# Dummy transposes in planned early holes of TensorE's queue, and a new planned order of all queues

### What is the reference?

```python
x = L0_attn_x                                            # (32, 256, 128) f32
x = x + 0.5 * _L0_ffn_ref(_layernorm(x), ...)            # layer 0: W_r, W_k, W_v, mu_r, mu_k
x = x + _L0_attn_ref(_layernorm(x), ...)                 # layer 1: one head of 128, S = 256
x = x + 0.5 * _L0_ffn_ref(_layernorm(x), ...)            # layer 2: the same as layer 0
x = x + 0.5 * _L1_ffn_ref(_layernorm(x), ...)            # layer 3: ternary weight, alpha, bias
x = x + _L1_attn_ref(_layernorm(x), ...)                 # 16 heads of 64, W_qkv (128, 3072), W_out (1024, 128)
x = x + 0.5 * _L1_ffn_ref(_layernorm(x), ...)            # the same ternary layer again
return x

def _L1_attn_ref(x, W_qkv, b_qkv, W_out, b_out):
    qkv = (x @ W_qkv + b_qkv).reshape(b, s, 3, H, D)
    q, k, v = (qkv[:, :, 0], qkv[:, :, 1], qkv[:, :, 2])
    k = k + pos_enc[None, :, None, :]
    scores = jnp.einsum('bqhd,bkhd->bhqk', q, k) / sqrt(D)
    out = jnp.einsum('bhqk,bkhd->bqhd', softmax(scores), v)
    return out.reshape(b, s, H * D) @ W_out + b_out

def ternary_quantize(w):                                 # in _L1_ffn_ref
    delta = 0.7 * jnp.mean(jnp.abs(w))
    return jnp.where(w > delta, 1.0, jnp.where(w < -delta, -1.0, 0.0))
```

### What does the change do?

The constants of the scheduler get other values. For the order of all queues this means other start times, hops and ranks; the four 512-column pieces of W_qkv's queries and keys whose low part was made by VectorE for pieces 2 and 3 and by GpSimd for 0 and 1 are now all made by VectorE (pieces 4 and 5, the values, stay on GpSimd). The transpose of the ternary weight and its sum go to bank 3 and no longer to bank 2, with waits in an order that suits this. The scheduler now notes the planned duration of each TensorE step. Wherever its plan leaves TensorE free for over 0.109 us ahead of a step, up to the first "maxima 0" of the second stage, `run_chains` puts `int((hole - 0.109) * 0.409 / 0.11)` transposes of the identity into bank 2 ahead of that step. They write a bank part that nobody reads.

```diff
-STARTS = (0.43, 5.54, 6.28, 9.22)
+STARTS = (0.77, 4.65, 6.38, 8.64)
 FIRST_WEIGHTS, LOADED = 4.3, (8.0, 9.0, 22.0, 18.5, 8.0)
-HOP, CHAIN, PLACED = 0.401, 0.466, 1.108
-LEAD, SLACK = (1.61, 0.25, 0.0, 0.18, 2.66, 0.16, 2.42, 0.02, 0.11), 0.33
-RANK = (-1, -1, 3, 1, 10, 8, -1, 24, 12)
+HOP, CHAIN, PLACED = 0.467, 0.404, 0.503
+LEAD, SLACK = (1.61, 0.25, 0.0, 0.18, 2.33, 0.92, 1.67, 0.02, 0.11), 0.257
+RANK = (-1, -1, 3, 1, 6, 8, -1, 24, -1)
-DVE_PIECES = (2, 3)
+DVE_PIECES = (0, 1, 2, 3)
+WARM_GAP, WARM_SHARE = 0.109, 0.409
...
-        MU_BANK, FR_BANK, FKV_BANK, ATTN0_BANK, TERN_BANK, BQKV_BANK = 2, 6, 3, 3, 2, 3
+        MU_BANK, FR_BANK, FKV_BANK, ATTN0_BANK, TERN_BANK, BQKV_BANK = 2, 6, 3, 3, 3, 3
...
         def tern_w_pe(pe):
-            pe.wait_ge(u["mu_ready"], 3)
+            pe.wait_ge(u["attn0_w_ready"], 2)
             pe.wait_ge(u["tern_w_loaded"], 16 * 2)
...
         def bqkv_pe(pe):
-            pe.wait_ge(u["attn0_w_ready"], 2)
+            pe.wait_ge(u["tern_w_ready"], 1)
...
-                 (BIASES, 0, bqkv_pe): [(ATTN0_W, 0, HOP)], (3, AWAY, "turn"): [(2, END, HOP)]}
+                 (TERN_W, 0, tern_w_pe): [(ATTN0_W, 0, HOP)], (BIASES, 0, bqkv_pe): [(TERN_W, 0, HOP)], (3, AWAY, "turn"): [(2, END, HOP)]}
...
+            if engine == "pe":
+                pe_us.append(us)
...
+        warm = {}
+        at, seen = 0.0, False
+        for k, (begin, s, layer, step) in enumerate(chain_steps["pe"]):
+            seen = seen or (s >= LOOP and step == "maxima 0")
+            if k and not seen and begin - at > WARM_GAP:
+                warm[k] = int((begin - at - WARM_GAP) * WARM_SHARE / 0.11)
+            at = begin + pe_us[k]
+
+        def keep_warm(pe, count):
+
+            if count:
+                pe.wait_ge(u["mu_ready"], 3)
+            for _ in range(count):
+                pe.transpose(banks[MU_BANK][:, 0:P], ident[:, :], ident[:, :])
+
         def run_chains(eng, name, pair_part):
-            for _, s, at, step in chain_steps[name]:
+            for k, (_, s, at, step) in enumerate(chain_steps[name]):
+                if name == "pe":
+                    keep_warm(eng, warm.get(k, 0))
...
             def row_max(t, par):
 
                 if t.n == 0 and par == 0:
-                    eng.wait_ge(u["tern_w_ready"], 1)
+                    eng.wait_ge(u["mu_ready"], 3)
```

More of the change, by code:

```diff
@@ L962, in macaron_kernel @@
         ready = [*STARTS, *LOADED] + [0.0] * len(PARTS)
-        ended, part_end, misc_end = {}, {}, {}
+        ended, part_end, misc_end, pe_us = {}, {}, {}, []
         def passed(s, layer, step):
```

### What did one profiled run look like?

The page is one execution under the profiler, slowest core; times in us unless marked ns, Lnnn a source line. Parts: engine busy times, 40 slices in busy tenths (PEclk is TensorE's granted clock), DMA queues, the critical chain, the costliest instruction groups (busy, mean ns, idle before and its releaser), DMA issues.

```text
span 251.9 us, 6705 instructions; the slowest of 8 cores (247.1 to 251.9 us)
## 1 busy us (share of the span) xinstructions
PE 230.9 (92%) x1741; PEld 215.2 (85%) x1741; DVE 157.2 (62%) x427; ACT 152.1 (60%) x354; POOL 92.3 (37%) x145
## 2 busy tenths in 40 slices
PE   6688794799899999999999999999999999999984
PEld 5576683578789899999999999999999999989973
DVE  4684356435897885688865867666686676563121
ACT  5543762137998677756863876786578776443400
POOL 2562663523574643225422424223352233211002
PEclk9999799559999999999999999999999999999999
DMA  4983000001231321112211112321113211200000
GB/s 117 96 222 125 1 1 0 4 0 42 52 78 43 88 49 39 43 46 68 59 43 46 43 45 60 84 49 46 43 45 85 63 46 42 69 19 3 21 3 21
DMA packets 13771, 12.91 MB, mean 51 GB/s; under 512 B 1646, under 2 KB 13608, under 8 KB 13608
## 3 DMA queue, kind: packets, MB, share of 16 engines
q1 hardware_dynamic: 13588, 12.42, 21.2%
q10 hardware_dynamic: 148, 0.07, 0.1%
HBM read 3.49 MB, written 0.52 MB: 16 GB/s over the span
## 4 chain that ended last, share of the span: by engine, by line
PE 74%; DMA 6%; issue 6%; DVE 5%; ACT 3%; SPq 3%; POOL 1%; DVEq 0%; ACTq 0%; POOLq 0%
PE bank L1096 22%; DMA outputs<-in_L_attn_W_qkv 6%; PE bank L1059 6%; PE bank L1102 6%; PE bank L1080 6%; PE bank L1081 5%; PE bank L1152 3%; PE bank L1041 3%; PE bank L1042 3%; PE bank L1043 3%; PE bank L408 2%; PE bank L546 2%; PE bank L1065 1%; PE bank L1143 1%; PE bank L450 1%
## 5 line engine op out<-in xcount | busy, mean ns | idle before, releaser
L1331 POOL TENSOR_TENSOR qk_parts<-k_sum,qk_parts 64x256 fp32r<-64x256 f32 x64 | 46.9, 734 | 78.9 <-ACT qk_parts L1236 74.1
L1096 PE MATMUL bank<-v,p 128*128 128x96 f32 x512 | 65.5, 273 | 0.3 <-ACT p L1198 0.2
L1096 PEld LDWEIGHTS bank<-v,p 128*128 128x128 f32 x512 | 62.0, 191 | 2.0 <-issue 1.6
L1263 DVE TENSOR_REDUCE nm<-bank 128x2 f32<-128x512 f32 x64 | 44.0, 688 | 23.5 <-PE bank L1059 23.0
L1198 ACT ACTIVATE p<-bank 128x512 f32<-128x512 f32 x64 | 35.3, 595 | 19.9 <-PE bank L1081 19.0
L1302 DVE SCALAR_TENSOR_TENSOR qk_parts<-bank,bqkv,qk_parts 64x256 fp32r<-64x256 f32 x64 | 30.7, 480 | 6.6 <-ACT qk_parts L1244 5.0
L1244 ACT ACTIVATE qk_parts<-bank,bqkv 64x256 fp32r<-64x256 f32 x64 | 30.0, 469 | 7.7 <-PE bank L1043 6.4
L1080 PE MATMUL bank<-qk_parts 128*128 128x256 f32 x128 | 33.5, 294 | 0.2
L1081 PE MATMUL bank<-qk_parts 128*128 128x256 f32 x128 | 32.0, 282 | 0.0
L1059 PE MATMUL bank<-qk_parts 128*128 128x256 f32 x128 | 29.3, 310 | 0.8 <-DVE nm L1263 0.8
L1236 ACT CAST qk_parts<-k_sum 64x256 fp32r<-64x256 f32 x64 | 25.8, 404 | 2.6 <-DVE k_sum L1315 0.8
(11 more groups left out here) (136 smaller groups left out, 410.6 us busy)
## 6 DMA issues: line engine op xcount, KB each, us to landing
qk_parts<-qk_parts SPq DMA_DIRECT2D x64, 128.0 KB, 2.5
outputs<-in_L_attn_W_qkv SPq DMA_DIRECT2D x1, 1536.0 KB, 16.2
qk_parts<-m_rows SPq DMA_DIRECT2D x64, 1.0 KB
wout<-in_L_attn_W_out SPq DMA_DIRECT2D x1, 512.0 KB
out<-x SPq DMA_DIRECT2D x4, 128.0 KB, 1.8
x<-in_x SPq DMA_DIRECT2D x1, 384.0 KB, 5.4
w_raw<-in_L_attn_w_qkv SPq DMA_DIRECT2D x1, 192.0 KB, 4.8
x<-in_x SPq DMA_DIRECT2D x1, 128.0 KB, 2.1
```

The costliest lines, as they stand in the source:

```text
L1096: mm = eng.matmul(o_pair()[:, par, j, :], p1[:, t.slot, par, c, j * P:(j + 1) * P], v1[:, c, 2 * t.pr + par, :], start=(c == 0), stop=(c = ...
L1263: eng.tensor_reduce(nm1[:, t.slot, par * J:(par + 1) * J], halves(MAX_BANK, S), AX_X, ALU.max, negate=True).then_inc(q["max_ready"], 1)
L1331: eng.tensor_tensor(k_parts[r, par, t.pr, :], k_sum[r, t.slot, :], k_ones[r, par, t.pr, :].bitcast(F32), ALU.subtract).then_inc(q["k_lo_re ...
```

### How fast was the old version?

| | |
|---|---|
| median of 3 runs | 253.67 us (253.01 to 254.6) |
| the profiled execution's own time | 253.59 us |
| its span in the trace (slowest core) | 251.9 us |
| spans of the 8 cores | 247.1 to 251.9 us |
| mean granted TensorE clock of the cores | 0.966 to 0.979 |
| TensorE matmuls busy (PE) | 230.9 us, 92% of the span |
| VectorE busy (DVE) | 157.2 us, 62% |
| ScalarE busy (ACT) | 152.1 us, 60% |
| GpSimd busy (POOL) | 92.3 us, 37% |

### What happened to the run time?

The changed kernel takes 244.1 us (median of 4 runs, 244.05 to 246.62) against 253.34 us before (4 runs). In some executions of any of these kernels the cores of one die show a lower granted clock than the others, or the time is over 1.5% above that kernel's fastest; the ratios leave these executions out.

The account below looks back on a forecast made before the run. TensorE was taken to bound the pair loop, chains of short steps the first stage. A clock gain of 4.5 us less about 0.5 us of costs, net some 4 us off 253.34 us, gave 249.6 us, range 246.0 to 254.0 us.

Parts of the forecast that it names:

- cheap work where the plan has holes: First stage: the change was said to add only this, with dummies that overrun real holes part of a 0.5 us cost.
- two more low parts of W_qkv on VectorE: First stage, VectorE: extra work counted as a cost, about 0.5 us together with dummies that run past their real hole.
- holding the clock: First stage: full clock saves 5.5 us late and 1.3 us early; about two thirds of 6.8 us counted, 4.5 us.
- the late dip: Lower clock from 42 to 60 us: 10.9 or so busy TensorE microseconds at half clock become half, 5.5 us less.
- the share of two thirds: Part of the 6.8 us counted as gain, since evictions, reductions and layer norm steps between matmuls do not shrink.
- if the dummies hold the clock: Condition on the first-stage gain: dummies in TensorE's holes keep the clock up, for 5.5 us late and about 1.3 early.
- The early dip: Lower clock from 24 to 30 us: about 1.3 us to gain, but may stay because ScalarE's queue waited 2.13 us.
- the first-stage gain: Whatever the stage before the pair loop ends earlier comes off the end nearly whole; net some 4 us.
- The way to the other side: First stage: real holes differ, clock still falls, dummies delay chains, queues stall more: 257 us; slower by over 1%, chance 0.13.

### Why was the prediction wrong: the new order was taken for a cost, and it is the gain?

The main cause of the outcome is the new order of the queues. Without any dummy it takes 243.44 us, ratio 0.9644 (0.9609 to 0.9679), the whole gain of the change (0.9656). On the mean of the cores it cuts the span from 249.4 to 240.9 us: 5.0 us of it are shorter matmuls (the same 1741, with 13.2 us at half clock before and 2.1 us after), and 3.5 us are less idle time of TensorE (20.0 to 16.5 us).

**The step that failed.** The forecast said that the change adds only cheap work where the plan has holes, and gave the new order a place in the sum only as a cost: two more low parts of W_qkv on VectorE, within 0.5 us. The new constants alone, with no dummies and the bias products in their early place, take 247.19 us, ratio 0.9742 (0.9690 to 0.9794). The move of the ternary products to bank 3 alone, with the two entries in the plan that put the bias products (`bv_rows_pe`, 8 products of the attention bias with W_out) late, takes 250.12 us, ratio 0.9866 (0.9803 to 0.9930). The 2.6% and 1.3% add up to 3.9%, a little more than the 3.6% of both together. The second one's first row maxima come 4.7 us earlier (mean of the cores), but its pair loop takes 188.9 us and not 186.4, which with the new constants it does not. How the order does it is seen on TensorE's timeline around the late hole. Core 1 before (start us, us, engine, line, operation, count, [idle before <-releaser]):

```profile
35.35 1.06 PE L561 MATMUL bank<-work 128*128 128x128 f32 x8
37.97 0.68 PE L569 MATMUL bank<-wT,work 128*128 128x128 f32 x4 [1.57 <-ACT work L599]
39.66 0.56 PE L408 MATMUL bank<-ident,xn 128*128 128x128 f32 x2 [1.00 <-DVE xn L395]
40.82 1.19 PE L646 MATMUL bank<-wT,xT 128*128 128x128 f32 x4 [0.61 <-ACT xT L652]
41.81 0.64 PE L408 MATMUL bank<-ident,xn 128*128 128x128 f32 x2
43.07 1.19 PE L535 MATMUL bank<-xT,w_A 128*128 128x256 f32 x2 [0.62 <-ACT xT L577]
44.05 1.06 PE L538 MATMUL bank<-wT,xT 128*128 128x128 f32 x4
45.99 2.04 PE L546 MATMUL bank<-xT,work 128*128 128x256 f32 x4 [0.88 <-ACT work L585]
```

Core 1 with the new order and no dummies:

```profile
35.65 1.95 PE L360 MATMUL bank<-wout,bqkv 128*128 128x128 f32 x16
37.44 1.06 PE L562 MATMUL bank<-work 128*128 128x128 f32 x8
39.36 0.68 PE L570 MATMUL bank<-wT,work 128*128 128x128 f32 x4 [0.87 <-ACT work L600]
39.88 0.60 PE L409 MATMUL bank<-ident,xn 128*128 128x128 f32 x4
40.88 0.68 PE L647 MATMUL bank<-wT,xT 128*128 128x128 f32 x4 [0.39 <-ACT xT L653]
41.40 0.60 PE L536 MATMUL bank<-xT,w_A 128*128 128x256 f32 x2
41.83 0.60 PE L539 MATMUL bank<-wT,xT 128*128 128x128 f32 x4
43.32 1.10 PE L547 MATMUL bank<-xT,work 128*128 128x256 f32 x4 [0.88 <-ACT work L586]
```

Before, each step of one sequence waits for its own eviction or layer norm, hole after hole, and from 40.82 us on the rows show the lower level: the ternary product takes 1.19 us for 0.68. In the new order the bias products, which belong to no sequence's next step, stand right ahead of the stretch, and the turns (transposes) of two sequences come together (four transposes at 39.88 us and not two and two), so that one's work fills the other's wait. The bias products had stood at 28.4 to 30.3 us, ahead of a transpose whose input was written by 29.7 us. Their late place alone, in the old order, gains nothing (253.74 us, ratio 0.9981, 0.9946 to 1.0017): the clock fell all the same, only later, and on five cores also in the hole that they had left. With the new constants it does count, together with the paired turns, which come from the same two entries of the plan: 247.19 us with the old place, 243.44 us with the new (ratios 0.9742 and 0.9644).

These rows show less than half of the gain of core 1. The score matmuls in their last row start 2.7 us earlier; the first row maxima of the pair loop start 7.1 us earlier (62.6 and 55.5 us). In between the clock before stood at 0.50 until 54 us, and TensorE did 22 matmuls in 5.37 busy us from 48 to 54 us, against 41 in 5.48 with the new order; and three steps that stood ahead of the first row maxima (some ten matmuls) stand in the pair loop, which takes no longer for it (186.5 and 186.1 us). With the new constants alone the same score matmuls start at 46.04 us, no earlier than before, and the first row maxima at 58.3: what the constants gain on this core, 4.3 us, lies behind the rows shown.

**The clock was sized well, for the wrong kernel.** The forecast took 4.5 us, and 4 us net of the dummies' cost, for holding the clock. Dummies in the old order, with nothing else changed in the order, do just that: time at half clock from 13.2 to 1.7 us, and the time to 249.24 us, ratio 0.9859 (0.9835 to 0.9883), which is 3.6 us. The forecast's 249.6 us is close to the time of that kernel, in part by luck: TensorE was busy for 3.73 us from 24 to 30 us, with 3.0 of the 6 us at half clock, so by the working that the forecast used for the late dip the early one holds 1.9 busy us at half clock and gives 0.9 us, not 1.3, and the share of two thirds was a guess. Nor is the price of the clock a fixed one: with the new constants and the bias products in their old place, dummies took the time at half clock from 9.4 to 0.5 us and the mean span from 244.0 to 242.6 us, 1.4 us and not 3.3. In the kernel that was changed the same gain is taken by the order already, and the dummies add nothing to it: 243.44 us without and 244.1 us with them, whose ratios can't be told apart. The forecast's condition, "if the dummies hold the clock", was met and was not the cause.

The Trainium skill, "TensorE: Matmul & The Clock Gate", in the part on the clock gate, says that this gate has two levels only, 1.2 and 2.4 GHz. The trace agrees for this gate: on core 1 the stretch of 42 to 48 us stands at 0.50 before and at 1.00 in the new order, and the four score matmuls take 2.04 us at the one and 1.10 us at the other; values between are means of a stretch in which the clock changed.

**The early dip.** The forecast said that the dip from 24 to 30 us may well stay, because ScalarE's queue stood 2.13 us for the load of W_qkv. On that core it went: the first cast started at 25.3 us before and at 24.1 us after, without a wait, since the load landed sooner in this execution. The other seven cores never had that dip (granted clock 1.00 from 24 to 30 us). One core's late load was part of what made the slowest core: its 251.9 us stood 2.5 us above the mean of 249.4, and after the change the slowest stands 0.4 us above the mean. How much of that is the order's doing and how much the luck of one load is open.

**What held.** The forecast passed the first-stage gain on to the end nearly whole, since TensorE binds the pair loop. It is so: 186.2 us from the first row maxima of the pair loop to the end before, 186.5 us after (slowest cores). It need not be: with the move to bank 3 and its two entries in the plan alone, the loop gave 2.5 us back on the mean of the cores. The way to the other side, a clock that falls anyway and queues that stall more, for 257 us, didn't come.

**What stays open.** Which of the constants does the work (the four low parts on VectorE, the ranks or the hops) was not tried, and why the pair loop takes three more steps for nothing with them and not without them was not followed. The late bias products and the paired turns together help beyond the clock: with dummies and a held clock, the kernel takes 246.27 us with both in their old place, ratio 0.9721 (0.9655 to 0.9787), against 244.1 us, 0.9656 (0.9581 to 0.9732), in the new. These intervals overlap, but the mean spans of the eight cores in four executions each do not (242.4 to 242.7 us against 240.8 to 241.3 us). Which of the two it is, or one of the few other steps that moved with them, was not tried apart.

### What carries over to other kernels?

When a diff changes both a filler and the plan of in-order queues, price the plan by itself: read which real work could lie in the hole, and what stands ahead of a waiting chain that nobody needs yet. Filling holes with real steps of another chain can give the clock back as dummies do and shortens the path as well: here the order gave 9.7 us of 253 (9.0 by the ratio), dummies in the old order 3.9 (3.6 by the ratio), and both together no more than the order. A profile that shows dummies and a full clock does not show that the dummies made it: leave them out once.

### What did the runs show of the hardware?

In the kernel before, the clock fell on all eight cores between about 40 and 46 us, though no single hole of TensorE in the 10 us ahead of that was longer than 1.57 us (on core 1 TensorE was busy for 2.82 of the 6 us from 36 to 42). In the new order without dummies it stayed up on core 1, with 4.74 and 4.09 busy us in the two stretches from 36 to 48 us, and fell for some 3.4 us on core 3, with 3.86 busy us from 36 to 42.

For 100 us all eight cores ran TensorE busy throughout, with f32 matmuls on the kernel's own data, at a granted clock of 1.00 in the profiled execution. Cores 0 and 6 of the changed kernel (stretch, length, busy us and count of TensorE's matmuls, its weight loads, VectorE, ScalarE and GpSimd, then the granted clock, DMA share, GB/s):

```profile
100.00:200.00 100.00, 100.00 (x840) 97.56 (x839) 70.70 (x165) 72.84 (x163) 34.35 (x51) 1.00 0.23 55
...
100.00:200.00 100.00, 100.00 (x840) 97.54 (x839) 70.95 (x167) 72.83 (x162) 34.31 (x50) 1.00 0.23 55
```

The Trainium skill, "TensorE: Matmul & The Clock Gate", in its warning on the peak-current limiter, says that on the default power profile a die goes to 13/16 of the clock once three of its cores run dense matmuls. In this execution four did on each die and the rows say 1.00; by that rule the loop would show 0.81. The measurement decides for this kernel and execution. Which power profile the chip ran is not on record.
